# Spreading the four heads of an attention tick over TensorE's work

**Profiler page.** How to read it: one execution, slowest core, us unless ns; L and a number is a source line. 1 busy time by engine, 2 the same in 40 slices (tenths; PEclk the granted TensorE clock), 3 DMA queues, 4 the chain that set the end, 5 groups by cost and what they waited for, 6 DMA issues and landing times.

```text
span 1932.6 us, 26289 instructions
## 1 busy us (share of the span) xinstructions
PE 1608.3 (83%) x8384; PEld 654.7 (34%) x8384; DVE 1342.0 (69%) x4116; ACT 1032.1 (53%) x2039; POOL 587.6 (30%) x830
## 2 busy tenths in 40 slices
PE   3479888898889888898888988888888988788766
PEld 1133223343234333433234333433234332233232
DVE  3487698768786788768777777867877677566123
ACT  1126555645655556555656466555655456455623
POOL 3444243401642035411643035410534016110210
PEclk9679899999999999999999999999999999899988
DMA  2724726332265044441363134541353323600300
GB/s 84 117 56 80 119 68 95 73 66 56 81 106 99 15 108 81 81 85 26 112 106 69 44 70 97 97 92 18 105 93 73 46 56 90 89 23 1 95 17 22
DMA packets 103035, 140.61 MB, mean 73 GB/s; under 512 B 14192, under 2 KB 66544, under 8 KB 102896
## 3 DMA queue, kind: packets, MB, share of 16 engines
q1 hardware_dynamic: 102896, 138.92, 36.1%
HBM read 87.23 MB, written 50.86 MB: 71 GB/s over the span
## 4 chain that ended last, share of the span: by engine, by line
PE 51%; ACT 19%; DVE 13%; DMA 7%; issue 6%; POOL 3%; SPq 1%; POOLq 0%; ACTq 0%; DVEq 0%
PE ps L832 50%; ACT prob L603 11%; DVE ps L721 5%; DMA QS<-q_parts_dram 3%; DMA recip_dram<-den 2%; ACT raw L660 2%; ACT raw L655 1%; DVE rec L810 1%; DMA rec<-recip_dram 1%; DVE rec L811 1%; DVE oT L815 1%; DVE oT L813 1%; DMA QS<-shp 1%; ACT parts L581 1%; ACT oT L566 1%
## 5 line engine op out<-in xcount | busy, mean ns | idle before, releaser
L721 DVE CUSTOM_DVE_ANT_0 ps<-ps,mask 128x512 f32<-128x512 f32 (+3 forms) x1536 | 826.3, 580 | 367.9 <-PE ps L832 363.9
L603 ACT ACTIVATE prob<-ps 128x512 f32<-128x512 f32 (+1 forms) x1280 | 633.7, 556 | 442.5 <-PE ps L832 440.5
L832 PE MATMUL ps<-QS,KS 99*128 99x512 bf16 (+3 forms) x1536 | 425.6, 342 | 168.1 <-ACT prob L603 136.5
L832 PE MATMUL ps<-KS,QS 96*128 96x512 bf16 (+3 forms) x1536 | 452.2, 343 | 84.3 <-DVE mx L721 60.2
L508 POOL TENSOR_SCALAR_AFFINE_SELECT prob<-prob 128x256 f32<-128x256 f32 (+1 forms) x384 | 202.4, 528 | 981.1 <-ACT prob L603 980.2
L832 PE MATMUL ps<-prob,V 128*32 128x512 f32 (+3 forms) x3072 | 318.4, 502 | 5.4 <-POOL prob L508 5.4
L832 PEld LDWEIGHTS ps<-KS,QS 96*128 96x128 bf16 x1536 | 146.4, 100 | 433.1 <-DVE mx L721 271.8
L832 PEld LDWEIGHTS ps<-QS,KS 99*128 99x128 bf16 x1536 | 140.0, 100 | 435.1 <-ACT prob L603 341.6
L721 DVE DVE_READ_ACCUMULATOR2_ANT mx<- 128x1 f32 x1536 | 216.6, 141 | 0.2
L832 PE MATMUL ps<-oT,w_s 128*128 128x512 f32 x384 | 190.3, 619 | 0.0
L832 PE MATMUL ps<-prob,w_s 64*128 64x256 f32 (+2 forms) x576 | 158.0, 475 | 8.5 <-ACT prob L652 4.6
(11 more groups left out here) (83 smaller groups left out, 1389.4 us busy)
## 6 DMA issues: line engine op xcount, KB each, us to landing
KS<-k_parts_dram SPq DMA_DIRECT2D x192, 128.0 KB, 6.8
QS<-q_parts_dram SPq DMA_DIRECT2D x192, 128.0 KB, 7.4
q_parts_dram<-parts SPq DMA_DIRECT2D x32, 384.0 KB, 2.9
k_parts_dram<-parts SPq DMA_DIRECT2D x32, 384.0 KB, 2.9
heads_dram<-osb SPq DMA_DIRECT2D x24, 512.0 KB, 3.5
xn<-in_x SPq DMA_DIRECT2D x8, 1024.0 KB, 8.1
res<-in_x SPq DMA_DIRECT2D x8, 1024.0 KB, 6.9
out_y<-res SPq DMA_DIRECT2D x8, 1024.0 KB, 8.3
```

What stands on the lines that cost most here:

```text
L603: a.activation(prob[:, buffer(b, step, pair), h % 2, 0:w], ps[:, s_bank(n), 0:w], ACT.Exp, scale=float(D) ** -0.5).then_inc(s_free, 1)
L721: v.tensor_tensor_reduce(out=bank, in0=bank, in1=mask[:, off:off + w], scale=1.0, scalar=NEG, op0=ALU.add, op1=ALU.max, accum_out=mx[:, g ...
L832: return t_.matmul(dst, lhsT, rhs, start=first, stop=last)
```

**Timings so far.**

- time, median of 3 runs: 1939.58 us (1934.9 to 1940.56)
- the profiled execution: its own time, its span: 1934.34 us, 1932.6 us
- TensorE (PE) busy: 1608.3 us, 83%
- VectorE (DVE) busy: 1342.0 us, 69%
- ScalarE (ACT) busy: 1032.1 us, 53%
- GpSimd (POOL) busy: 587.6 us, 30%
- chain that ended last, by engine: PE 51%, ACT 19%, DVE 13%, DMA 7%, issue 6%, POOL 3%
- one exponential (line 603), x1280: 556 ns
- one maximum (line 721), x1536: 580 ns, and 141 ns to read its accumulator
- granted TensorE clock, mean: 0.953

**Computes.**

```python
# x: (8, 1024, 256) float32; 16 heads of 16 columns
def attn(x, Wqkv, Wo, bo):
    q, k, v = split_heads(x @ Wqkv)
    q, k = rope(q), rope(k)
    att = einsum('bhqd,bhkd->bhqk', q, k) * 16 ** -0.5
    att = softmax(where(causal, att, -inf))
    return heads_to_columns(einsum('bhqk,bhkd->bhqd', att, v)) @ Wo + bo

x = x + attn(layernorm(x), Wqkv, Wo, bo)
x = x + ffn(layernorm(x), ...)   # 3 cycles of a 256-256-128-64-1 GELU network whose
return x                         # sigmoid gates an update of the 256 columns
```

**Change tried.** The heads one by one, and bank 7 between the exponentials.

TensorE's tick goes from heads 0, 1 / units / heads 2, 3 / units / value product / units / bank 7 / units to head 0 / units / head 1 / value product / units / head 2 / units / bank 7 / head 3 / units. ScalarE's tick goes from bank 7 of the tick before / output copy / exponentials 0 to 3 / splits to output copy / exponential 0 / splits / exponentials 1, 2 / bank 7 of this tick / exponential 3. VectorE's and GpSimd's lists are as they were.

```diff
@@ ScalarE
-            def exponentials(b, step):
+            def exponential(b, step, h):
                 w = sum(block_w for _, block_w, _ in STEPS[step % NS][1])
-                for h in range(HG):
-                    pair, n = h // 2, exp_at(b, step, h)
-                    act.wait_ge(s_mm, n)
-                    ...
+                pair, n = h // 2, exp_at(b, step, h)
+                act.wait_ge(s_mm, n)
+                if h % 2 == 0 and pv_at(b, step, pair) > NP:
+                    act.wait_ge(pv, pv_at(b, step, pair) - NP)
+                a.activation(prob[:, buffer(b, step, pair), h % 2, 0:w], ps[:, s_bank(n), 0:w], ACT.Exp,
+                             scale=float(D) ** -0.5).then_inc(s_free, 1)
 
             def tick(b, t):
-                from_bank7(b, t - 1)
                 ...
                 if live(b):
-                    exponentials(b, t)
+                    exponential(b, t, 0)
                 if live(b + NEXT):
                     split(b + NEXT, t)
+                if live(b):
+                    exponential(b, t, 1)
+                    exponential(b, t, 2)
+                from_bank7(b, t)
+                if live(b):
+                    exponential(b, t, 3)
@@ TensorE
-            def scores(b, step, pair):
+            def scores(b, step, h):
                 ...
-                for h in (2 * pair, 2 * pair + 1):
-                    n = exp_at(b, step, h)
-                    if n > 3:
-                        pe.wait_ge(s_free, n - 3)
-                    ...
+                if n > 3:
+                    pe.wait_ge(s_free, n - 3)
+                for j, w, off in blocks:
+                    ins = mm(ps[:, s_bank(n), off:off + w], KS[:, g, h, j * P:(j + 1) * P],
+                             QS[:, g, h, (c + 1) * CW - w:(c + 1) * CW], True, True)
+                ins.then_inc(s_mm, 1)
@@ tick
                 units(share(k, 4, 0))
                 if live(b):
                     scores(b, t, 1)
-                units(share(k, 4, 1))
                 if live(b) and (LAG <= t < F_AT or t >= F_AT + LAG):
                     times_v(b, t - LAG)
                 if live(b + PAST) and t < LAG:
                     times_v(b + PAST, NX + t - LAG)
+                units(share(k, 4, 1))
+                if live(b):
+                    scores(b, t, 2)
                 units(share(k, 4, 2))
                 into_bank7(b, t)
+                if live(b):
+                    scores(b, t, 3)
                 units(share(k, 4, 3))
```

More of the change, by code:

```diff
@@ L921, in max_unit @@
                    KS[0:ROWS, g, j, c * CW:c * CW + w], True, True).then_inc(a_mm, 1)
-            def scores(b, step, pair):
+            def scores(b, step, h):
                 g, (c, blocks) = step // NS, STEPS[step % NS]
-                if step % NS == 0 and pair == 0:
+                n = exp_at(b, step, h)
+                if step % NS == 0 and h == 0:
                     pe.wait_ge(m_st, 48 * (NG * b + g + 1))
-                if exp_at(b, step, pair) == 1:
+                if n == 1:
                     pe.wait_ge(k_ones, 1)
-                if step == F_AT and pair == 0 and live(b + PAST):
+                if step == F_AT and h == 0 and live(b + PAST):
                     pe.wait_ge(f_act, f_at(b + PAST, CYCLES - 1, 4, NC - 1))
-                for h in (2 * pair, 2 * pair + 1):
-                    n = exp_at(b, step, h)
-                    if n > 3:
-                        pe.wait_ge(s_free, n - 3)
[L935 to L938, removed]
+                if n > 3:
[4 more added lines that the diff above has]
+                ins.then_inc(s_mm, 1)
             def times_v(b, step):
```

**Estimate beforehand.** The prediction took TensorE to bound the ticks, stopped most by ScalarE's exponentials. Its sum was 1939.6 - 116 (exponential waits) + 30 (VectorE) + 15 (output copies, masks, splits), about 1869 us, range 1815 to 1928 us.

**Effect.** New time over old: 0.9592, so faster.

The changed kernel took 1860.4 us, median of 4 runs (1859.32 to 1863.69); the kernel before, in the same comparison, 1940.07 us. The ratio is 0.9592, 95% interval 0.9564 to 0.9620: 79.7 us or 4.1% faster.

What follows compares the result with a forecast made beforehand.

Steps and rivals of the forecast that it cites:

- Where time is lost: In the ticks TensorE is the engine to shorten; ScalarE's exponentials stop it most, 136.5 us in 290 waits.
- the bank 7 copy ahead of the first exponential: TensorE's fourth head waited 0.53 us for its tick's first exponential, queued behind the 0.60 us copy.
- the third exponential waits for the value product: ScalarE idled 1.04 us mid-tick for its probability buffer; the next tick's second head on TensorE then waited 0.37 us.
- What the heads' spreading buys: In TensorE's tick, heads spread singly give each exponential most of a tick before its bank is wanted; no separate size.
- only the fourth: In ScalarE's tick, the moved bank 7 copy delays no exponential but the fourth; no separate size.
- the way to the other side: Splits wait behind GpSimd's masks, ScalarE stalls mid-tick, VectorE's waits double: about 1983 us; slower given 0.11.
- 116 us out: TensorE's waits for exponentials in the ticks: 85% of 136.5 us removed.
- 30 us back from VectorE: TensorE's waits for VectorE's maxima grow from 60.2 us by 30 us.
- 15 us back elsewhere: In the ticks, less finished output copies and masks, and splits between the first two exponentials, cost 15 us more.
- ticks a tenth shorter: Ticks shrink about a tenth, putting VectorE's busy share near 0.9 to 0.95; part of the 30 us growth.
- the tighter bursts of maxima: VectorE's maxima come in tighter bursts on three banks; part of the 30 us growth in waits.

**Why the prediction came close, and which of its steps missed.**

**The main cause.** In the kernel before, TensorE made the scores of a tick's fourth head shortly behind the first head's, into the bank that the first head's exponential had to clear. That wait was 108.7 of the 136.5 us that TensorE idled for exponentials. The change puts the value product (1.06 us) and other work between them. With the fourth head alone moved to where the change has it, the kernel took 1847.49 us, 92.4 us faster than before, where the whole change took 1860.4 us, 79.7 us faster; ScalarE's half of the change gives some 14 us back, as told below.

**Where time is lost: held.** The prediction said that what stops TensorE in the ticks is ScalarE's exponentials, and that TensorE's order cures it. A full frame (40 ticks and one network) shrank by 9.3 us, all of it in the ticks, and the waits for exponentials fell from 136.5 to 37.8 us. The forecast was 1869 us, the range 1815 to 1928; measured were 1860.4 us.

**The two causes that it named were not equal.** It put the fourth head's wait down to the bank 7 copy ahead of the first exponential, and gave as a second cause that the third exponential waits for the value product. With the copy alone moved behind the second exponential the kernel gained only 19.8 us, and 80.2 of the 108.7 us of the fourth heads' waits stayed. With the fourth head moved and the third exponential still waiting for the product, most of the gain was there: 92.4 us, against 107 us with the value product alone moved ahead of the third head. Both waits are in the timeline of the kernel before, but the prediction priced them as one, and by far the most of the gain belongs to the first, the fourth head's, with a copy in front or without.

**What the heads' spreading buys: missed.** The prediction counted on the four heads standing one by one, so that each exponential has most of a tick. With the heads left in pairs and only the value product moved, the kernel took 1830.38 us, the fastest of all. TensorE's new order without ScalarE's took 1843.06 us. Why pairs are still faster, by some 13 us, no run isolates. TensorE's waits for VectorE are alike in both (94.1 and 93.8 us); what differs most in the traces is its wait for the output copy of bank 6, 17.3 us with pairs and 27.6 us with single heads, and its busy time, 1560.8 and 1565.2 us.

**What ScalarE's new order costs: missed.** The prediction moved the bank 7 copy ahead of the fourth exponential, where it was to delay "only the fourth", and the operand splits (ScalarE's copies into bf16 parts) between the first two, and gave masks, splits and output copies together 15 us. With ScalarE's new order and TensorE's old one the kernel became 0.6% slower, 1949.11 us against 1937.41, as the third head there waits for the fourth exponential of the tick before (57.2 us, 2.3 before). Under TensorE's new order that wait is gone, and the sentence on the copy holds as far as the runs can tell: with the copy in its new place and the splits put back behind the fourth exponential the kernel took 0.9530 of the time before, with all of ScalarE's old order 0.9518. The whole change took 0.9592, so ScalarE's new order cost some 14 us, and most of that goes with the splits' place. That the splits wait behind GpSimd's masks is what the prediction named as the way to the other side, and it is in the timeline of the changed kernel:

```profile
987.64 1.89 PE L836 MATMUL ps<-wo_s,oT 128*128 128x256 f32 x8
...
989.37 0.33 PE L836 MATMUL ps<-QS,KS 99*128 99x384 bf16 x1
...
989.74 0.49 ACT L602 ACTIVATE prob<-ps 128x384 f32<-128x384 f32 x1 [2.26 <-PE ps L836]
...
990.12 0.59 ACT L594 ACTIVATE osb<-ps 128x512 f32<-128x512 f32 x1
990.29 0.42 POOL L508 TENSOR_SCALAR_AFFINE_SELECT prob<-prob 128x256 f32<-128x256 f32 x1 [1.49 <-ACT prob L602]
...
990.60 0.50 ACT L602 ACTIVATE prob<-ps 128x384 f32<-128x384 f32 x1
990.69 1.16 POOL L480 TENSOR_TENSOR raw<-rot,parts 128x512 f32<-128x512 f32 x1
...
990.77 1.06 PE L836 MATMUL ps<-prob,V 128*32 128x512 f32 x8 [0.30 <-ACT osb L594]
...
991.88 0.63 ACT L585 ACTIVATE parts<-raw 128x512 bf16<-128x512 f32 x1 [0.78 <-POOL raw L480]
...
992.42 0.85 ACT L602 ACTIVATE prob<-ps 128x384 f32<-128x384 f32 x2
```

The last exponential of a tick (989.74) comes late: it waited 2.26 us for its scores (989.37), which TensorE now makes behind the work for bank 7 (987.64, 1.89 us). GpSimd's mask (990.29) waits for it, the subtraction that a split needs (990.69, 1.16 us) stands behind the mask, and the split (991.88) holds up the second and third exponential (992.42). Over the kernel ScalarE idled 83.0 us for that subtraction, 9.9 us before. With the splits put back behind the fourth exponential the wait was 4.0 us and the time 1846.81 us. So the place of the splits alone cost about 12 us by the ratios (0.9592 against 0.9530) at much the same mean granted clock (0.943 and 0.944 in the profiled executions); the size is known only roughly, as the two intervals touch, and whether it would cost as much with the copy in its old place was not run. TensorE's wait for the output copy, seen here at 990.77, adds up to 20.5 us, from none. Its wait for masks cost nothing more (4.6 us, 5.4 before).

**The sum.** It was 116 us out, 30 us back from VectorE, 15 us back elsewhere, 71 us in all; measured were 79.7 us. By TensorE's waits in the two traces its terms were 98.7 us out, 32.6 us back from VectorE, 20.5 us from the output copy and 7.8 us from a DMA (13.1 to 20.9 us). By those four terms 37.8 us would have been left. TensorE's whole idle time (span less busy) fell by 39.6 us, from 324.3 to 284.7, and its busy time by 34.0 us, from 1608.3 to 1574.3, with the same matmuls. Together that is the 73.6 us of the two spans. So the term for the exponentials was too large, what came back was sized too small, and a part that no idle row shows and the prediction did not have made up for it: a stop also lengthens busy time. The kernel before shows how:

```profile
1000.97 0.81 PE L832 MATMUL ps<-QS,KS 99*128 99x512 bf16 x3
...
1002.31 0.39 PE L832 MATMUL ps<-QS,KS 99*128 99x512 bf16 x1 [0.53 <-ACT prob L603]
```

Three in a row take 0.81 us, one behind a wait 0.39 us: (0.81 - 0.39) / 2 = 0.21 us for each that follows, so a matmul that starts after a stop shows 0.18 us more as busy. TensorE's wait rows add up to 440 stops before and 306 after; 134 times 0.18 is an estimated 24 of the 34.0 us. The rest is not traced. As terms sized too large and too small made up for each other, it is in part luck that the total, 1869 us against 1860.4, came so close. The Trainium skill, "Perfetto Trace Analysis", section "Identifying the Most-Contended Engine", says that matmul busy share is not a good measure of how close a kernel is to its limit, because pipelined matmuls look smaller in the trace; the 34.0 us less for the same 8384 matmuls are in line with that.

**Part of the gain given back by VectorE: held in size, not in its working.** TensorE's waits for the row maxima grew from 60.2 to 92.8 us, 32.6 us, where 30 us was forecast. But the prediction got there from ticks a tenth shorter and VectorE busy 0.9 to 0.95 of the time in them. In the first three full frames the 40 ticks took 154.5 us on average, 163.8 before, which is 6% shorter, and VectorE was busy 0.83 of that time, 0.79 before; the two stretches that the prediction read (0.82 and 0.87) lay above the average. So the size owes something to luck. The waits were much the same, 92.7 to 102.3 us, in the four other kernels with a new order on TensorE: with only the value product moved, with only the fourth head moved, with TensorE's whole new order and ScalarE's old one, and with the whole change but the splits put back. That points to the shorter tick rather than to the tighter bursts of maxima that the prediction also blamed; no run separates the two.

**What to carry to other kernels.**

Where one engine fills a few banks in turn and another empties them, measure the distance in the filling engine's list between a bank's fill and its next fill, and put the work that is already there into the shortest gap: here one block of code moved ahead of another was worth more than the whole rearrangement. Before adding such a reordering on the emptying engine too, ask of each piece put between two of its urgent instructions which third engine it waits for. And count a stop of TensorE at more than its idle time.

**What the runs showed that was not expected.**

The wait for VectorE that remains may in part be one of VectorE for GpSimd. In the kernel after, two normalisations (`xn<-res`) in the same tick of the frame as GpSimd's rope work, and below them two elsewhere:

```profile
972.48 1.15 POOL L475 TENSOR_TENSOR parts<-raw,parts 128x512 bf16<-128x512 f32 x1
972.61 2.44 DVE L691 TENSOR_SCALAR xn<-res,mv,rstd 128x256 f32<-128x256 f32 x2 [0.19 <-POOL rstd L469]
973.59 1.31 POOL L488 TENSOR_TENSOR rot<-raw,cos_s 128x512 f32<-128x512 f32 x1
...
975.51 0.34 PE L836 MATMUL ps<-KS,QS 96*128 96x384 bf16 x1 [1.13 <-DVE mx L725]
```

```profile
1003.71 0.73 DVE L691 TENSOR_SCALAR xn<-res,mv,rstd 128x256 f32<-128x256 f32 x2
```

The pair took 2.44 us beside two GpSimd operations and 0.73 us where GpSimd ran nothing, and TensorE then waited 1.13 us for a maximum that stood behind them. It was so before the change too (2.27 us). Over the whole kernel after, the 59 normalisations that no GpSimd operation overlapped took 0.41 us at most, and the 69 that one overlapped up to 1.37 us. The Trainium skill, "SBUF — State Buffer", section "Who interferes with whom", says that VectorE in a two-port mode and GpSimd contend for one pair of ports, and that the later one blocks for the whole of the other's instruction; these two lengths fit that, but no run here took the overlap away, so it isn't shown to be the cause.
